# Token blocks of 256, 256, 512, 512, 512 with a first block in channel halves, in a recurrent mixing and mixture-of-experts layer

## The edit

Blocks are 256, 256, 512, 512, 512 tokens and all loops over them are unrolled. The first block's mixing is done by halves of the channels: a scan, a weighing, a reciprocal and a sum for 128 channels at a time, its h is split straight from PSUM, and the tiles 0 to 3 (0 and 1 before) get their routing weights by products in PSUM. Four loads of constants become one. For blocks after the first, normalisation is an activation on ScalarE (scale rs, bias -mean*rs) and not a VectorE operation. Two x buffers alternate by block; the copy of x1 into a buffer of its own is gone, and the next x load waits for the store of the block before last. The weight loads wait for the first x load, 6 weight tiles are split in the head and 16 in the first block, the VectorE's share of these being tiles 8, 11, 14, 17, 20.

```diff
-MAIN = 384
+WIDTHS = (256, 256, 512, 512, 512)
+BLOCKS = len(WIDTHS)
-EARLY = 9
-EARLY_LN = 3
-DVE_SPLITS = (10, 11, 13, 14)
+EARLY = 6
+SPREAD = 4
+DVE_SPLITS = (8, 11, 14, 17, 20)
...
-        x_x1 = sb("x_x1", [P, CC * TOK])
+        x_x1 = [sb(f"x_x1_{i}", [P, CC * TOK]) for i in range(2)]
-        x1 = sb("x1", [P, CC * TOK])
...
+        def x_of(b):
+            return x_x1[b % 2]
...
         @block.sync
-            sp.dma_start(params[:, :, :], decay_u).then_inc(params_in.sem, 16)
-            sp.dma_start(gw[:, :, :], gate_w).then_inc(params_in.sem, 16)
-            sp.dma_start(g_raw[:, 0:1], gates[0:1].partition_broadcast(P)).then_inc(params_in.sem, 16)
-            sp.dma_start(g_raw[:, 1:2], gates[1:2].partition_broadcast(P)).then_inc(params_in.sem, 16)
-            for j in range(EARLY + STAGE):
+            sp.dma_start(const[:, :], consts).then_inc(consts_in.sem, 16)
+            sp.wait_ge(xk_in.sem, xk_in.at(0))
+            for j in range(EARLY + STAGE - 1):
                 load_w(j)
...
         @block.tensor
+            turn_k(0)
+            turn_x1(0)
+            turn_h(0)
+            pe.wait_ge(consts_in.sem, 16)
+            logits(0)
+            gate_up(0, 0)
+            gate_up(0, 1)
+            turn_cw(0)
             spread_cw(0)
+            spread_cw(1)
+            later_tiles(0, 2)
...
         @block.scalar
+            def normalise(b, dst, src, mrs_done, norm_done):
+                act.wait_ge(mrs_done.sem, mrs_done.at(b))
+                for i in range(RUNS[b]):
+                    nc.scalar.activation(dst[:, i, :], src[:, i, :], ACT.Identity, bias=minus_mrs[:, i:i + 1],
+                                         scale=rs[:, i:i + 1]).then_inc(norm_done.sem, 1)
...
-            def keep_x1(b):
-                if not first(b):
-                    act.wait_ge(stored.sem, stored.at(b - 1))
-                act.wait_ge(x1_turned.sem, x1_turned.at(b))
-                nc.scalar.copy(flat(x1, b), flat(x_x1, b)).then_inc(x1_kept.sem, 1)
...
+            def head_h():
+                for i in range(RUNS[0]):
+                    act.wait_ge(h_turned.sem, h_turned.at(0, i + 1))
+                    nc.scalar.copy(h_hi[:, :, i * STEPS:(i + 1) * STEPS],
+                                   ps_tok[:, lane(0, i), :].rearrange("p (c t) -> p c t", c=CC)
+                                   ).then_inc(h_hi_ready.sem, 1)
...
         @block.gpsimd
+            def head_weigh(c):
+                pool.wait_ge(v_in.sem, v_in.at(0))
+                pool.wait_ge(sum_b.sem, sum_b.at(0, c + 1))
+                nc.gpsimd.tensor_tensor(chan(e1_h, 0)[:, c, :], chan(e1_h, 0)[:, c, :], chan(v_a, 0)[:, c, :],
+                                        ALU.mult).then_inc(ev_ready.sem, 1)
+                pool.wait_ge(e2_ready.sem, e2_ready.at(0, c + 1))
+                nc.gpsimd.tensor_tensor(chan(num_y, 0)[:, c, :], chan(e2_den, 0)[:, c, :], chan(v_a, 0)[:, c, :],
+                                        ALU.mult).then_inc(ev2_ready.sem, 1)
...
-                    if ahead and j == 4:
+                    if ahead and j == 5:
                         weigh_v_new(b + 1)
-                    if ahead and j == 6:
+                    if ahead and j == 7:
                         weigh_v(b + 1)
...
         @block.vector
+            for c in range(CC):
+                dve.wait_ge(e1_ready.sem, e1_ready.at(0, c + 1))
+                head_sums(c, b_h, e1_h, sum_b)
...
+            for c in range(CC):
+                dve.wait_ge(ev_ready.sem, ev_ready.at(0, c + 1))
+                dve.wait_ge(ev2_ready.sem, ev2_ready.at(0, c + 1))
+                head_sums(c, v_a, e1_h, sum_a)
+                part = runs(den(0), 0)[:, c, :, 1:STEPS]
+                dve.wait_ge(den_ready.sem, den_ready.at(0, c + 1))
+                nc.vector.reciprocal(part, part).then_inc(rden_ready.sem, 1)
```

More of the change, by code:

```diff
@@ L44 @@
 TOKENS = SEQS * STEPS
-MAIN = 384
+WIDTHS = (256, 256, 512, 512, 512)
+BLOCKS = len(WIDTHS)
+START = tuple(sum(WIDTHS[:b]) for b in range(BLOCKS))
+RUNS = tuple(w // STEPS for w in WIDTHS)
 TOK = 512
-BLOCKS = (TOKENS - TOK) // MAIN + 1
 TILES = EXPERTS * FEAT // P
@@ L52 @@
 EPS = 1e-5
-EARLY = 9
-EARLY_LN = 3
-DVE_SPLITS = (10, 11, 13, 14)
+EARLY = 6
+SPREAD = 4
+DVE_SPLITS = (8, 11, 14, 17, 20)
 EXP_SLOTS = (3, 18)
 RECIPS = 6
+CONSTS = 2 * CC + 2 + CC * EXPERTS
+ONCE = (1,) * BLOCKS
+BY_C = (CC,) * BLOCKS
+BY_SEQ = RUNS
+HEAD_C = (CC,) + (1,) * (BLOCKS - 1)
+HEAD_C_SEQ = (CC,) + RUNS[1:]
+BY_TILE = (TILES,) * BLOCKS
+DMA = (16,) * BLOCKS
 def owners(j):
@@ L66, with __init__, width, lane @@
 class Signal:
-    def __init__(self, sem, per):
-        self.sem, self.per = sem, per
+    def __init__(self, sem, counts):
+        self.sem, self.counts = sem, counts
     def at(self, b, k=None):
[L73 to L83, removed]
-def bank_mates(b, i):
[L89 to L101, removed]
+        return sum(self.counts[:b]) + (self.counts[b] if k is None else k)
+def width(b):
+    return WIDTHS[b]
+def lane(b, i):
+    return 2 * i if b == 0 else i
+def bank_mates(b, i):
+    return i + 1 if b == 0 else min(RUNS[b], i // 2 * 2 + 2)
+def program(nc, x_tok, x_chan, v_chan, w_all, consts, out):
     cw_rows = nc.dram_tensor("cw_rows", (BLOCKS, EXPERTS, TOK), F32, kind="Internal").ap()
@@ L225, in cw_arrived @@
         def cw_arrived(b, j):
[L227 to L247, removed]
+            from_j = SPREAD if b == 0 else 0
+            return cw_in[j % 2].at(b, 16 * sum(len(owners(i)) for i in range(from_j, j + 1) if i % 2 == j % 2))
         block = ctx.enter_context(nc.Block())
@@ L278, in store_result @@
                     sp.wait_ge(out_ready.sem, out_ready.at(b, c + 1))
-                    sp.dma_start(out[:, c, bass.ds(b * MAIN, width(b))], chan(x1, b)[:, c, :]).then_inc(stored.sem, 16)
-            def tiles(b):
+                    sp.dma_start(out[:, c, START[b]:START[b] + width(b)],
+                                 chan(x_of(b), b)[:, c, :]).then_inc(stored.sem, 16)
+            sp.dma_start(const[:, :], consts).then_inc(consts_in.sem, 16)
+            sp.wait_ge(xk_in.sem, xk_in.at(0))
+            for j in range(EARLY + STAGE - 1):
+                load_w(j)
+            store_cw(0)
+            for j in range(SPREAD, TILES):
+                spread_cw(0, j)
+                if j - SPREAD + EARLY + STAGE - 1 < TILES:
+                    load_w(j - SPREAD + EARLY + STAGE - 1)
+            for b in range(1, BLOCKS):
+                store_cw(b)
+                spread_cw(b, 0)
+                spread_cw(b, 1)
+                store_result(b - 1)
                 for j in range(2, TILES):
                     spread_cw(b, j)
[L284 to L293, removed]
-            sp.dma_start(params[:, :, :], decay_u).then_inc(params_in.sem, 16)
-            sp.dma_start(gw[:, :, :], gate_w).then_inc(params_in.sem, 16)
-            sp.dma_start(g_raw[:, 0:1], gates[0:1].partition_broadcast(P)).then_inc(params_in.sem, 16)
-            sp.dma_start(g_raw[:, 1:2], gates[1:2].partition_broadcast(P)).then_inc(params_in.sem, 16)
-            for j in range(EARLY + STAGE):
[L300 to L306, removed]
             store_result(BLOCKS - 1)
@@ L326, in turn_k @@
             def turn_k(b):
-                if not first(b):
+                if b == 1:
+                    pe.wait_ge(act_ready.sem, act_ready.at(0, SPREAD))
+                if b > 0:
                     pe.wait_ge(cw_copied.sem, cw_copied.at(b - 1))
-                for n in range(width(b) // P):
+                for n in range(RUNS[b]):
                     pe.wait_ge(k_norm.sem, k_norm.at(b, n + 1))
@@ L379, in mix @@
             def mix(b, slot):
[L380 removed]
+                if slot == (4 if b == 1 else 3):
                     turn_k(b)
@@ L403, in gate_up @@
                 n = b * TILES + j
-                if first(b):
+                if b == 0:
                     wait_w_lo(pe, j)
-                if not (first(b) and j < 2):
+                if n >= 2:
                     pe.wait_ge(silu_ready.sem, n - 1)
                 by_h(b, ps_gate[:, j % 2, 0:width(b)], j, 0).then_inc(gate_done.sem, 1)
-                if not (first(b) and j < 2):
+                if n >= 2:
                     pe.wait_ge(gu_ready.sem, n - 1)
@@ L416, in down @@
                 for c in range(CC):
-                    if j == 0 and not first(b):
+                    if j == 0 and b > 0:
                         pe.wait_ge(out_ready.sem, out_ready.at(b - 1, c + 1))
@@ L425, in down, with later_tiles @@
                 mm.then_inc(down_done.sem, 1)
-            def tiles(b, ahead):
-                for j in range(1, TILES):
+            def later_tiles(b, from_j):
+                for j in range(from_j, TILES):
                     gate_up(b, j)
-                    if first(b) and j == 1:
-                        pe.wait_ge(cw_copied.sem, 1)
-                        spread_cw(1)
+                    if b == 0 and j == 2:
```

(203 more changed lines are left out.)

351 lines of the change are left out of this document (190 added, 161 removed).

## The program it belongs to

```python
x = x + tanh(g_xattn) * wkv(time_decay, time_first, layernorm(x), ctx)   # recurrence over the 128 steps
x = x + tanh(g_ffn) * moe(layernorm(x))

# wkv, per sequence and channel, w = -exp(time_decay), u = time_first (in its stabilised form):
#   y_t = (sum_{s<t} exp(w*(t-1-s) + k_s) v_s + exp(u + k_t) v_t) / (the same sum without v)
# moe: scores = softmax(h @ gate_w.T), the 6 largest of 16 kept as cw (not renormalised), and
def moe(h):
    y = 0
    for e in range(16):                       # 176 features for each expert
        out = (silu(h @ w_gate[e].T) * (h @ w_up[e].T)) @ w_down[e].T
        y = y + cw[:, e:e + 1] * out
    return y
```

## The kernel as it stood

| | before |
|---|---|
| median of 3 runs | 456.36 us |
| span of the profiled execution | 452.3 us |
| PE busy | 403.6 us (89%) |
| PEld busy | 376.3 us (83%) |
| DVE busy | 281.6 us (62%) |
| ACT busy | 176.3 us (39%) |
| POOL busy | 193.4 us (43%) |

### One profiled run, no edit

The page is one execution under the profiler, slowest core; times in us unless marked ns, Lnnn a source line. Parts: engine busy times, 40 slices in busy tenths (PEclk is TensorE's granted clock), DMA queues, the critical chain, the costliest instruction groups (busy, mean ns, idle before and its releaser), DMA issues. The chain is left out here.

```text
span 452.3 us, 6633 instructions
## 1 busy us (share of the span) xinstructions
PE 403.6 (89%) x2174; PEld 376.3 (83%) x2174; DVE 281.6 (62%) x540; ACT 176.3 (39%) x318; POOL 193.4 (43%) x158
## 2 busy tenths in 40 slices
PE   0117999879999999999999999899889999999996
PEld 0106998859999999999999999789889988888884
DVE  2987678795456698457499744669964543233333
ACT  1505566422545423362732354353224433332231
POOL 1679558963234633323532423373332333332232
PEclk9999999988999999999999999999989999999999
DMA  7127545411143322115232214422111232221221
GB/s 229 51 70 243 159 141 158 132 41 55 54 117 114 87 67 61 66 49 154 68 86 62 70 52 97 140 86 67 54 54 51 68 104 71 70 67 51 70 71 46
DMA packets 25466, 40.21 MB, mean 89 GB/s; under 512 B 4240, under 2 KB 18384, under 8 KB 25440
## 3 DMA queue, kind: packets, MB, share of 16 engines
q1 hardware_dynamic: 22000, 33.59, 24.8%
q10 hardware_dynamic: 3440, 6.29, 4.7%
HBM read 37.64 MB, written 2.23 MB: 88 GB/s over the span
## 5 line engine op out<-in xcount | busy, mean ns | idle before, releaser
L631 POOL TENSOR_TENSOR a_lo<-a,a_hi 128x384 fp32r<-128x384 f32 (+1 forms) x110 | 122.6, 1115 | 221.9 <-ACT a_hi L546 221.9
L844 DVE TENSOR_TENSOR a<-a,ps_up 128x384 f32<-128x384 f32 (+1 forms) x110 | 63.5, 577 | 126.7 <-PE ps_up L320 110.5
L546 ACT CAST a_hi<-a 128x384 fp32r<-128x384 f32 (+1 forms) x110 | 58.9, 536 | 201.9 <-DVE a L851 194.2
L315 PE MATMUL ps_gate<-h_hi,w_hi 128*128 128x384 f32 (+1 forms) x220 | 79.0, 359 | 0.2 <-ACT a L534 0.2
L315 PE MATMUL ps_up<-h_hi,w_hi 128*128 128x384 f32 (+1 forms) x220 | 77.2, 351 | 0.3 <-DVE a L844 0.3
L316 PE MATMUL ps_up<-h_hi,w_lo 128*128 128x384 f32 (+1 forms) x220 | 77.1, 350 | 0.0
L316 PE MATMUL ps_gate<-h_hi,w_lo 128*128 128x384 f32 (+1 forms) x220 | 77.0, 350 | 0.0
L315 PE MATMUL ps_y<-a_hi,w_hi 128*128 128x384 f32 (+1 forms) x220 | 76.5, 348 | 0.2 <-ACT a_hi L546 0.2
L316 PE MATMUL ps_y<-a_hi,w_lo 128*128 128x384 f32 (+1 forms) x220 | 76.3, 347 | 0.0
L851 DVE TENSOR_TENSOR a<-a,cw_b 128x384 f32<-128x384 f32 (+1 forms) x108 | 69.0, 639 | 11.7 <-DMA cw_b<-cw_rows 5.3
L534 ACT ACTIVATE a<-ps_gate 128x384 f32<-128x384 f32 (+1 forms) x110 | 56.1, 510 | 34.8 <-PE ps_gate L320 25.8
(11 more groups left out here) (80 smaller groups left out, 400.9 us busy)
## 6 DMA issues: line engine op xcount, KB each, us to landing
w_raw<-w_all SPq DMA_DIRECT2D x22, 384.0 KB, 3.2
cw_b<-cw_rows SPq DMA_DIRECT2D x35, 192.0 KB, 3.1
cw_b<-cw_rows SPq DMA_DIRECT2D x16, 168.0 KB, 2.8
cw_b<-cw_rows SPq DMA_DIRECT2D x16, 144.0 KB, 2.7
cw_b<-cw_rows SPq DMA_DIRECT2D x8, 256.0 KB, 3.2
cw_b<-cw_rows SPq DMA_DIRECT2D x20, 96.0 KB, 2.7
cw_b<-cw_rows SPq DMA_DIRECT2D x15, 120.0 KB, 2.4
xk<-x_tok ACTq DMA_DIRECT2D x4, 384.0 KB, 4.0
```

The lines of the kernel that those rows point to most:

```text
L315: nc.tensor.matmul(dst, w[0], m_hi, start=start, stop=False)
L546: nc.scalar.copy(a_hi[:, j % 2, 0:width(b)], a32[:, j % 2, 0:width(b)]).then_inc(a_hi_ready.sem, 1)
L631: nc.gpsimd.tensor_tensor(a_lo[:, j % 2, 0:width(b)], a32[:, j % 2, 0:width(b)], a_hi[:, j % 2, 0:width(b)].bitcast(F32), ALU.subtract).th ...
L844: nc.vector.tensor_tensor(a, a, ps_up[:, j % 2, 0:width(b)], ALU.mult).then_inc(gu_ready.sem, 1)
```

## Measured

Change in run time: +5.5%.

The changed kernel took 480.9 us (median of 4 runs, 478.26 to 481.71) where the kernel before took 455.4 us beside it: a ratio of 1.0548 with a 95% interval of 1.0494 to 1.0602, so 5.5% slower.

| | before | after |
|---|---|---|
| span of the profiled execution | 452.3 us | 479.9 us |
| PE busy | 403.6 us (89%) | 415.2 us (87%) |
| DVE busy | 281.6 us (62%) | 271.4 us (57%) |
| ACT busy | 176.3 us (39%) | 186.7 us (39%) |
| POOL busy | 193.4 us (43%) | 194.4 us (40%) |

A forecast was written before the change was run, and what follows sets the result against it. TensorE was taken to bound the kernel once the head is over. From 456.4 us, 12 for the head and 5 for the blocks came off and 4 for stalls was added: 443.4; predicted 443, 8 in 10 between 432 and 455.

The forecast's parts named there:

- Equal floors: All blocks: products alone need 366 us before and after, with six products at 256 columns estimated at 0.72 us.
- The head: Before the blocks: one constant load and a shorter chain on 256 tokens end it near 26 us, gaining 12 us.
- The single load of constants: In the head: one load in place of four removes some 3.5 us of a 4.4 us wait.
- the chain behind it: In the head: serial VectorE, GpSimd and ScalarE work falls from 28 us at 384 tokens to 19 at 256.
- The step that failed: In the blocks: four rounds of mixing, each 8 to 12 us over the floor, 5 us less than before in sum.
- 4 us for stalls: Blocks 1 and 2: 4 us lost to more weight splits in the first and mixing 512 tokens in the second.
- a middle block was taken for 80 us: Kernel before: a middle block takes about 80 us against a floor of 69, the rest transposes and waits for VectorE.
- The sum for block 2: Mixing 512 tokens under tiles of 256: VectorE has about 48 us of work against TensorE's 52.
- 16 splits in place of 13: Block 1: 16 weight tiles must be split in about 50 us instead of 13 in 84.
- The other side that it named: Blocks 1 and 2: GpSimd and VectorE lag, TensorE idles, its clock drops; costs 20 us, ending at 460; slower 0.08.
- The wide blocks: Mixing under wide tiles: 8 to 12 us over the floor for each round.

## Afterwards

### Why the prediction was wrong

The prediction said 443 us, faster than the 455.4 of the kernel before; the change took 480.9 us. The floor of a block is here the time of its products alone. Blocks are counted from 1 here; the prediction's blocks 0 and 1 are blocks 1 and 2.

**The main cause.** The first two blocks shrank from 384 to 256 tokens, but not in time: they took 85.2 and 73.7 us before and 89.0 and 72.5 us after, although their products alone fell from 69 to 48 us each. Two things fill them. In the first block the loads of weight tiles are issued one tile before they are needed and not four: ScalarE waits 26.3 us for them. With the loads two tiles earlier and nothing else altered the kernel took 465.8 us, 15 less, and the block 72.4 us. In the second block, the mixing of 512 tokens hides under products for 256. With widths of 256, 384, 384, 512, 512 the kernel took 471.0 us, 10 less, and with four blocks of 256 one that mixes 256 tokens took 56 us and one that mixes 512 took 70. With both edits the kernel took 458.7 us, which gives back 22 of the 25.5 us that the change cost.

**Equal floors: right.** The prediction held that products cost the same in all widths, with six at 256 columns in 0.72 us. The trace after shows 0.72 us.

**The head: right in kind, too large.** One load of constants and a head of 256 tokens were to gain 12 us at the first product. They gained 7.8 (38.8 to 31.0 us), 10.5 at the first SiLU. The single load of constants gave more than its 3.5 us: the first normalisation starts 4.9 us earlier. The mis-sized term is the chain behind it, put at 28 us before and 19 after; it took 28.0 and 25.2. Of the 6 us between forecast and trace about 2 are the exponentials' wait behind the split of the first weight tile, which is loaded only after x; where the rest comes from was not tried.

**The step that failed: "I expect 8 to 12 us over the floor each, and 5 us less than before in sum" for the blocks, with 4 us for stalls.** The narrow blocks had 41 and 25 us over the floor, and blocks 1 to 4 together 38 us more than before and not 5 less. The starting point was misread too: a middle block was taken for 80 us, from a window that is longer than a block, and takes 73.7, 5 over its floor, so there was little left to gain. The sum for block 2 compared work with work: 48 us for VectorE, 52 for TensorE. VectorE's 47.2 us of work were forecast well, but the block took 72.5 us. The work is not spread evenly: in 20 us of the block VectorE is busy for 19.7, and before that TensorE stands 4.6 us for the first normalised input. That this comes from engines in order with two buffers a tile, and from transfers and chains that do not shrink with the tile, is argued; what is shown is that with 256 tokens to mix the same block takes 56 us. For block 1 the prediction counted 16 splits in place of 13, and not when their loads are issued. The lead stands in the code: beside tile j, once tile j-2 is done, weight tile j+5 is loaded (`j - SPREAD + EARLY + STAGE - 1`), and weight tile j+6 is split with tile j; before, j+11 (`j - 2 + EARLY + STAGE`) was loaded and j+9 split. The prediction gave this wait no term.

**The other side that it named was the right kind, but not the engine.** It gave 460 us if GpSimd and VectorE could not keep up under the narrow tiles and the clock dropped. The clock did drop, to a mean of 0.87 in block 1 and 0.93 in block 2, but with the loads earlier block 1 had nearly the same work, a mean clock of 1.00 and 17 us less. So in block 1 it was the order of the DMA queue first; whether the 24 us over the floor that remain come from those two engines was not tried.

**The wide blocks: a little better than forecast.** Blocks 3 and 4, with 512 tokens mixed under 512, took 5 and 7 us over their floor where 8 to 12 were forecast, in line with 5 for 384 under 384 before. The old fourth block (512 tokens mixed under 384), which the prediction did not look at by itself, had 14 and was the warning: a third more to mix than its own width cost 9 us there, and in the change's second block it is twice its own width.

**Normalisation on ScalarE** is not a cause that these runs can show: with it put back on VectorE the kernel took 477.9 us, with an interval that overlaps that of the change, and TensorE's wait for its result was 5.3 us in place of 5.4.

The kernel with both edits is still 3 us over the kernel before, in spite of a head that is 10.5 us shorter. Its first block takes 78.4 us, 30 over the floor where it was 16 before; blocks 2 to 4 have 5, 14 and 5 us, in sum the 24 of before. So it is the first block that eats up the head's gain, and why it does is open.

### What to carry to other kernels

When work for the next block hides under this one, size them as pairs: a narrow block followed by a wide one can leave the wide one's preparation uncovered, and a balance of busy times over the whole block does not show it. Where tiles become shorter, recount every lead that is given in tiles (buffers, loads issued ahead) in microseconds; a lead of one tile that cost about 3 us in the kernel with wide tiles held back 15 us in the one with narrow tiles. Read the time over the floor block by block before the change: the block whose neighbour is already wider tells what the next step will cost.

### What the runs showed of the hardware

A short stall is paid twice. In the first block after, TensorE stood up to 4.5 us at a time, and its granted clock went between its two levels, 2.4 and 1.2 GHz, with a mean of 0.87. One turn, by windows (us, busy time of PE, PEld, DVE, ACT and POOL, granted clock in parts of the full 2.4 GHz, DMA share, GB/s) and by weight loads:

```profile
93.00:98.20 5.20, 4.33 (x32) 3.76 (x31) 4.60 (x10) 1.50 (x3) 2.46 (x2) 1.00 0.27 47
98.20:102.70 4.50, 0.04 (x1) 0.00 (x0) 0.00 (x0) 1.16 (x3) 0.00 (x0) 0.95 0.28 95
102.70:104.00 1.30, 1.27 (x6) 1.27 (x6) 0.98 (x2) 0.26 (x1) 1.25 (x2) 0.50 0.00 0
...
110.00:112.00 2.00, 2.00 (x11) 2.00 (x11) 0.31 (x1) 0.38 (x1) 0.29 (x1) 0.50 0.20 65
```

```profile
108.60 0.33 PEld L291 LDWEIGHTS ps_gate<-h_hi,w_hi 128*128 128x128 f32 x1
...
109.89 0.33 PEld L291 LDWEIGHTS ps_up<-h_hi,w_hi 128*128 128x128 f32 x1
```

At the lower level six products of 256 columns took 1.28 us, so a tile took 3.8 us and not 2.2. With the loads two tiles earlier TensorE waited 9.4 us less in this block, and it was busy 7.2 us less for the same 438 records of products. The Trainium skill, page "TensorE: Matmul & The Clock Gate", section "HAM oscillation — how this bites in real kernels", tells of such swings when a kernel waits between short bursts of products. The traces agree: the mean was 1.00 once the loads came earlier.

VectorE's product of two SBUF operands stretches when GpSimd starts with it. Its median is 0.43 us; here it ended 0.28 us after GpSimd's subtraction (timeline after):

```profile
102.99 0.42 DVE L860 TENSOR_TENSOR a<-a,ps_up 128x256 f32<-128x256 f32 x1 [5.28 <-ACT a L532]
103.44 1.81 POOL L590 TENSOR_TENSOR w_lo<-w_raw,w_hi 128x768 fp32r<-128x768 f32 x1
103.44 2.09 DVE L867 TENSOR_TENSOR a<-a,cw_b 128x256 f32<-128x256 f32 x1
```

In block 1 after, the mean of that product was 977 ns over 18, and that of the one with an operand in PSUM 416 ns over 22. The Trainium skill, page "SBUF — State Buffer", section "Who interferes with whom", says that a VectorE instruction with two SBUF inputs contends with a GpSimd instruction that reads SBUF. The traces agree. In the kernel before, the mean in block 1 was 713 ns at 384 columns, over 20, where 560 ns was the median: it was there too. As an estimate from these means and medians, the stretch took 3 us of VectorE's time in block 1 before and 10 us after. With the loads two tiles earlier this product's mean was 644 ns, but that of VectorE's own five weight subtractions was 2,503 ns and not 1,282.
